# A recommendation tower on one core: the fields of a tile turned in one go, and other loads of the field pairs

**Trace summary.** How to read it: one execution, slowest core, us unless ns; L and a number is a source line. 1 busy time by engine, 2 the same in 40 slices (tenths; PEclk the granted TensorE clock), 3 DMA queues, 4 the chain that set the end, 5 groups by cost and what they waited for, 6 DMA issues and landing times.

```text
span 2313.3 us, 44294 instructions
## 1 busy us (share of the span) xinstructions
PE 2191.7 (95%) x9008; PEld 1657.4 (72%) x9008; DVE 1933.3 (84%) x5304; ACT 1785.2 (77%) x6415; POOL 1293.9 (56%) x1185
## 2 busy tenths in 40 slices
PE   0679999999999999999999999999999999999999
PEld 0457777777777777777777777777777777777765
DVE  1368889898898988888898889889888988988882
ACT  0368788788887888888788878878887888888884
POOL 7545655565665656566565656556555655654120
PEclk9999999999999999999999999999999999999989
DMA  3479889888998988899889888988898898888770
GB/s 90 103 171 191 185 181 193 188 182 184 194 190 179 192 189 184 180 196 191 180 185 192 189 177 189 195 187 181 190 191 181 185 195 188 184 183 188 160 129 1
DMA packets 179174, 405.44 MB, mean 175 GB/s; under 512 B 34653, under 2 KB 78601, under 8 KB 178105
## 3 DMA queue, kind: packets, MB, share of 16 engines
q0 software_dynamic: 94528, 257.06, 61.2%
q1 hardware_dynamic: 84374, 146.58, 22.0%
q10 hardware_dynamic: 84, 0.14, 0.0%
HBM read 124.88 MB, written 8.66 MB: 58 GB/s over the span
## 4 chain that ended last, share of the span: by engine, by line
PE 73%; DVE 8%; DMA 7%; issue 5%; POOL 4%; SPq 1%; ACT 1%; DVEq 1%; POOLq 0%; ACTq 0%
PE parts L939 19%; PE parts L941 19%; PE parts L940 19%; PE x_sum L903 13%; DVE lanes L823 3%; DMA rows<-tbl,idx 3%; POOL rows L404 3%; DMA lanes<-lanes 2%; DVE pairs L660 1%; ACT scaled L565 1%; DMA other<-spread_from 1%; PE turned L887 1%; PE parts L970 1%; DVE folded L719 1%; DVE rest_low L679 1%
## 5 line engine op out<-in xcount | busy, mean ns | idle before, releaser
L939 PE MATMUL parts<-w_high,x_high 128*128 128x512 f32 (+1 forms) x2560 | 1151.9, 450 | 23.5 <-DVE lanes L823 21.9
L823 DVE SCALAR_TENSOR_TENSOR lanes<-parts,dve_fields,lanes 128x128 f32<-128x128 f32 x3328 | 951.0, 342 | 163.3 <-PE parts L941 160.3
L565 ACT ACTIVATE lanes<-parts,act_fields 128x128 f32<-128x128 f32 x3072 | 876.7, 401 | 272.1 <-PE parts L941 223.0
L941 PE MATMUL parts<-w_high,x_low 128*128 128x512 f32 (+1 forms) x2560 | 991.0, 387 | 0.0
L940 PE MATMUL parts<-w_low,x_high 128*128 128x512 f32 (+1 forms) x2560 | 990.1, 387 | 0.0
L565 ACT ACTIVATE scaled<-parts,act_fields 128x128 f32<-128x128 f32 x3072 | 841.2, 416 | 125.6 <-PE parts L941 125.5
L404 POOL DMA_INDIRECT rows<-tbl,idx x650 | 804.9, 1238 | 198.2 <-issue 196.3
L939 PEld LDWEIGHTS parts<-w_high,x_high 128*128 128x128 f32 x2560 | 482.5, 188 | 213.9 <-issue 60.1
L432 POOL DMA_DIRECT2D lanes<-scaled x256 | 250.0, 977 | 660.3 <-ACT scaled L565 600.2
L940 PEld LDWEIGHTS parts<-w_low,x_high 128*128 128x128 f32 x2560 | 483.2, 189 | 170.8 <-issue 89.7
L941 PEld LDWEIGHTS parts<-w_high,x_low 128*128 128x128 f32 x2560 | 481.5, 188 | 96.7
(11 more groups left out here) (101 smaller groups left out, 669.6 us busy)
## 6 DMA issues: line engine op xcount, KB each, us to landing
lanes<-scaled POOLq DMA_DIRECT2D x256, 768.0 KB, 7.1
other<-spread_from SPq DMA_DIRECT2D x384, 234.0 KB
lanes<-lanes POOLq DMA_DIRECT2D x256, 192.0 KB, 8.6
one<-spread_from SPq DMA_DIRECT2D x64, 234.0 KB
rows<-tbl,idx POOLq DMA_INDIRECT x650
spread_from<-fields_t SPq DMA_DIRECT2D x64, 132.0 KB
other<-spread_from SPq DMA_DIRECT2D x64, 88.0 KB
rest<-rest SPq DMA_DIRECT2D x63, 70.0 KB
```

The costliest lines, as they stand in the source:

```text
L565: last_one = nc.scalar.activation(into, parts[:, g % BANKS, S2 * j:S2 * (j + 1)], ACT.Copy, scale=act_fields[:, m, i:i + 1])
L823: nc.vector.scalar_tensor_tensor(out=into, in0=part, scalar=scale, in1=into if made else b2_rows[:], op0=ALU.mult, op1=ALU.add).then_inc(t ...
L939: nc.tensor.matmul(into, high, w2_high[:, w], start=True, stop=False)
L941: nc.tensor.matmul(into, low, w2_high[:, w], start=False, stop=True).then_inc(parts_made, 1)
```

**Timings so far.**

| | us |
|---|---|
| median of the timed runs | 2307.98 |
| time of the profiled execution | 2315.33 |
| its span | 2313.3 |
| TensorE (PE) busy, in the span | 2191.7 (95%) |
| VectorE (DVE) busy | 1933.3 (84%) |
| ScalarE (ACT) busy | 1785.2 (77%) |
| GpSimd (POOL) busy | 1293.9 (56%) |
| PE waiting for the second copy into `fields` (L649), from 200 to 2200 us | 5.6, in 13 waits |
| PE waiting for VectorE's `lanes` (L823), from 200 to 2200 us | 8.6, in 16 waits |
| PE busy on L887 (turning), whole span | 40.0, 256 matmuls |

**Computes.**

```python
e = stack([tbl_f[ids[:, f]] for f in range(39)], axis=1)      # (2048, 39, 16), float32
def cin_layer(x0, xk, W, b):                                  # S = 128 outputs
    return relu(einsum('bhd,bmd,shm->bsd', xk, x0, W) + b)
x1 = cin_layer(e, e, W1, b1)                                  # W1 (128, 39, 39)
x2 = cin_layer(e, x1, W2, b2)                                 # W2 (128, 128, 39)
h = concatenate([x1.sum(-1), x2.sum(-1), dense_ctx], axis=1)  # 272 columns
h = relu(h @ W_top1 + b_top1)
h = relu(h @ W_top2 + b_top2)
y = h @ W_top3
```

**Patch.**

- The whole tile of fields, 624 values a sample, is turned as 5 blocks of up to 128 instead of 4 transposes for each of 4 quarters. The second copy into `fields` (rows 39 to 65) goes.
- `fields_t` holds a whole tile. It is written to DRAM once a tile, by 4 DMAs (two for the rows, two for a repetition of the first 17 fields), instead of once a quarter.
- A quarter loads two large `one` and three large `other` blocks, where it loaded one and six. Chunk c multiplies `one[c % 2]` with `other[c // 2]`. The remainder has 36 pairs and is loaded by 4 DMAs from DRAM, where 8 came from `fields_t`.
- The loads of the quarter 3 ahead stand before `copy_rest`; the write and the loads for quarter 0 of the next tile stand behind it, at quarter 1.
- In the head ScalarE makes `w2_high`, `w2_low` comes behind the copy of the fields, ScalarE issues two of the four writes and the remainder's loads of quarter 0, and the loads of quarters 0, 1 and 2 all stand before `copy_rest(1)`.

```diff
+ONES, OTHERS = 2, 3
+CHUNKS = ONES * OTHERS
...
-REST_AT = {(0, 9): (2, 0)}
+REST_AT = {(1, 1): (2, 0)}
...
+            def write_wrapped(eng):
+                again, more = divmod(WRAPPED * DIM, P)
+                eng.dma_start(rows_out[FLAT:FLAT + P * again, :].rearrange("(k p) b -> p k b", p=P),
+                          fields_t[:, 0:again, :]).then_inc(fields_out, 16)
+                eng.dma_start(rows_out[FLAT + P * again:FLAT + P * again + more, :],
+                          fields_t[0:more, again, :]).then_inc(fields_out, 16)
...
+            def write_fields(t, first=False):
+                sp.wait_ge(fields_t_kept, t + 1)
+                whole = BLOCKS_T - 1
+                sp.dma_start(rows_out[0:P * whole, :].rearrange("(k p) b -> p k b", p=P),
+                             fields_t[:, 0:whole, :]).then_inc(fields_out, 16)
+                sp.dma_start(rows_out[P * whole:FLAT, :], fields_t[0:LAST_ROWS, whole, :]).then_inc(fields_out, 16)
+                if not first:
+                    write_wrapped(sp)
...
-                sp.wait_ge(fields_t_kept, t * QUARTERS + (q + 1))
-                sp.dma_start(spread_from[p], fields_t[:, p, :]).then_inc(fields_out[p], 16)
-                spread_rest(p)
-                sp.wait_ge(fields_out[p], t * (16 * QUARTERS // 2) + 16 * (q // 2 + 1))
+                sp.wait_ge(fields_out, t * (16 * OUT_DMAS) + 16 * OUT_DMAS)
+                if nth not in (0, 1):
+                    sp.wait_ge(pairs_made, t * (QUARTERS * CHUNKS) + CHUNKS * (q - 1))
+                    sp.wait_ge(rest_made, t * QUARTERS + (q - 1))
...
+                if nth != 0:
+                    spread_rest(sp, q)
+                spread_one(0)
+                sp.dma_start(other[SHIFTED:P, p, 0:EXTRA_OTHERS, :], ...).then_inc(extra_spread[p], 16)
+                spread_other(0)
+                spread_one(1)
+                spread_other(1)
+                spread_other(2)
...
+            write_fields(0, first=True)
             for quarter in range(AHEAD):
-                if quarter == 2:
-                    copy_rest(1)
-                spread_fields(0, quarter)
+                spread_fields(0, quarter, nth=quarter)
+            copy_rest(1)
...
                 for q in range(QUARTERS):
+                    ahead = q + AHEAD
+                    if ahead < QUARTERS:
+                        spread_fields(t, ahead)
+                    elif ahead > QUARTERS and not last:
+                        spread_fields(t + 1, ahead - QUARTERS)
                     if not (last and q + 2 >= QUARTERS):
                         copy_rest(t * QUARTERS + (q + 2))
-                    if not (last and q + AHEAD >= QUARTERS):
-                        spread_fields(t + (q + AHEAD) // QUARTERS, (q + AHEAD) % QUARTERS)
+                    if ahead == QUARTERS and not last:
+                        wait_spread_read(t)
+                        write_fields(t + 1)
+                        spread_fields(t + 1, 0)
...
-                for d in range(QDIMS):
-                    last_one = nc.tensor.transpose(turned[0:XFIELDS, q % 2, P * d:P * (d + 1)],
-                                                   fields[:, :, QDIMS * q + d], ident[:])
+                for b in range(BLOCKS_T):
+                    n = min(P, FLAT - P * b)
+                    at = P * (b % QDIMS)
+                    last_one = nc.tensor.transpose(turned[0:n, b // QDIMS, at:at + P], flat[:, P * b:P * b + n], ident[:])
```

More of the change, by code:

```diff
@@ L28 @@
 SHIFTS = FIELDS // 2 + 1
+ONES, OTHERS = 2, 3
+CHUNKS = ONES * OTHERS
 CHUNK_SHIFTS = 3
-CHUNKS = SHIFTS // CHUNK_SHIFTS
 SHIFTED = CHUNK_SHIFTS * FIELDS
 EXTRA = P - SHIFTED
+EXTRA_OTHERS = 2
 K18, K19 = SHIFTS - 2, SHIFTS - 1
[L34 to L40, removed]
+REST_FIRST = [(EXTRA, FIELDS - K18 - EXTRA), (FIELDS - K18 + EXTRA, K18 - EXTRA + 1)]
+REST_RUNS = [(2, 2, EXTRA + 1, (EXTRA + 1 + K18) % FIELDS, FIELDS - K18 - EXTRA - 1),
+             (1, 2, EXTRA, EXTRA + K19, FIELDS - K19 - EXTRA + 1),
+             (2 * (FIELDS - K18 - EXTRA), 2, FIELDS - K18 + EXTRA, EXTRA, K18 - EXTRA + 1),
+             (2 * (FIELDS - K18 - EXTRA) + 1, 2, FIELDS - K18 + EXTRA, EXTRA + 1, K18 - EXTRA)]
+REST_PAIRS = 2 * sum(n for _, n in REST_FIRST)
 REST = REST_PAIRS + 1
 REST_ROWS = 3 * REST
-XFIELDS = 66
+WRAPPED = ONES * OTHERS * CHUNK_SHIFTS - 1
+SPREAD_ROWS = FIELDS + WRAPPED
+FLAT = FIELDS * DIM
+BLOCKS_T = -(-FLAT // P)
+LAST_ROWS = FLAT - P * (BLOCKS_T - 1)
+OUT_DMAS = 4
 GROUP = 4
@@ L118, in chunk_at, with one_first, other_first @@
     return {**two_ahead, **first_places}.get(here)
+def one_first(i):
+    return ONES - 1 - i
+def other_first(j, shift):
+    return 1 + CHUNKS * shift + ONES * j
 def chunk_runs(c):
-    runs = [(i, CHUNK_SHIFTS, 0, CHUNK_SHIFTS * c + i, FIELDS) for i in range(CHUNK_SHIFTS)]
-    if c < len(EXTRA_PARTNERS):
-        runs.append((SHIFTED, 1, 0, EXTRA_PARTNERS[c], EXTRA))
+    i, j = c % ONES, c // ONES
+    runs = [(u, CHUNK_SHIFTS, one_first(i), other_first(j, u), FIELDS) for u in range(CHUNK_SHIFTS)]
+    if j < EXTRA_OTHERS:
+        runs.append((SHIFTED, 1, one_first(i), other_first(j, CHUNK_SHIFTS), EXTRA))
     return runs
@@ L155, in dlrm_tower @@
         rows = sb("rows", [P, FIELDS, DIM])
-        fields = sb("fields", [P, XFIELDS, DIM])
+        fields = sb("fields", [P, FIELDS, DIM])
         act_fields = sb("act_fields", [P, FIELDS, DIM])
         dve_fields = sb("dve_fields", [P, FIELDS, DIM])
-        fields_t = sb("fields_t", [XFIELDS, 2, QCOLS])
-        one = sb("one", [P, 2, QCOLS], f32r)[:].bitcast(f32)
-        other = sb("other", [P, 2, CHUNKS, QCOLS], f32r)[:].bitcast(f32)
+        fields_t = sb("fields_t", [P, BLOCKS_T, P])
+        one = sb("one", [P, 2, ONES, QCOLS], f32r)[:].bitcast(f32)
+        other = sb("other", [P, 2, OTHERS, QCOLS], f32r)[:].bitcast(f32)
+        dense3 = sb("dense3", [3 * DENSE, BATCH], f32r)
         rest_one = sb("rest_one", [REST, 2, QCOLS])
@@ L206, in dlrm_tower @@
         p1_low = top_parts[:, before_last:2 * before_last]
-        dense_parts = top_parts[0:3 * DENSE, 2 * before_last:2 * before_last + BATCH]
+        dense_parts = dense3[:]
         wt1_dense_parts = rest[0:3 * DENSE, :]
         wt1_whole = wt1_sb[:].rearrange("p c n -> p (c n)")
-        wt1_high = one.rearrange("p a n -> p (a n)").bitcast(f32r)
-        wt1_low = top_parts[:, 2 * before_last + BATCH:2 * before_last + BATCH + 2 * H1]
+        one_parts = one.rearrange("p a i n -> p (a i n)").bitcast(f32r)
+        wt1_high = one_parts[:, 0:2 * H1]
+        wt1_low = one_parts[:, 2 * H1:4 * H1]
         wt2_whole = wt2_sb[:].rearrange("p c n -> p (c n)")
@@ L250, in dlrm_tower @@
         fields_t_kept = sem("fields_t_kept")
-        fields_out = [sem(f"fields_out_{p}") for p in range(2)]
-        one_spread = [sem(f"one_spread_{p}") for p in range(2)]
-        other_spread = [[sem(f"other_spread_{p}_{c}") for c in range(CHUNKS)] for p in range(2)]
+        fields_out = sem("fields_out")
+        spread_begun = sem("spread_begun")
+        spread_read = sem("spread_read")
+        one_spread = [[sem(f"one_spread_{p}_{i}") for i in range(ONES)] for p in range(2)]
+        other_spread = [[sem(f"other_spread_{p}_{j}") for j in range(OTHERS)] for p in range(2)]
+        extra_spread = [sem(f"extra_spread_{p}") for p in range(2)]
         rest_spread = [sem(f"rest_spread_{p}") for p in range(2)]
@@ L295, in dlrm_tower, with from_dram, spread_rest @@
         USES = CHUNKS + 1
-        REST_COPIES = 16 * 2 * len(REST_RUNS)
+        REST_COPIES = 16 * 2 * len(REST_FIRST)
         TOP_LOADS = 7
+        rows_out = spread_from.rearrange("f d b -> (f d) b")
+        def from_dram(q, first, *steps):
+            at = spread_from[first:first + 1, QDIMS * q:QDIMS * q + 1, :]
+            return bass.AP(tensor=at.tensor, offset=at.offset, ap=[*steps, [1, QCOLS]])
+        def write_wrapped(eng):
[4 more added lines that the diff above has]
+                          fields_t[0:more, again, :]).then_inc(fields_out, 16)
+        def spread_rest(eng, q):
+            p, at, row = q % 2, 0, DIM * P
+            for m, n in REST_FIRST:
+                partner = (m + K18) % FIELDS
+                eng.dma_start(rest_one[at:at + 2 * n, p, :],
+                              from_dram(q, m, [row, n], [0, 2])).then_inc(rest_spread[p], 16)
+                eng.dma_start(rest_other[at:at + 2 * n, p, :],
+                              from_dram(q, partner, [row, n], [row, 2])).then_inc(rest_spread[p], 16)
+                at += 2 * n
         block = ctx.enter_context(nc.Block())
@@ L322, in _ @@
             sp.dma_start(bt2_sb[:], bt2).then_inc(top_loaded, 16)
[L324 to L336, removed]
@@ L338, in spread_fields @@
-            def spread_fields(t, q):
-                sp.wait_ge(fields_t_kept, t * QUARTERS + (q + 1))
-                p = q % 2
-                sp.dma_start(spread_from[p], fields_t[:, p, :]).then_inc(fields_out[p], 16)
-                spread_rest(p)
```

(118 more changed lines are left out.)

**Estimate beforehand.** The prediction took TensorE to bound the steady part. Savings of 15 (turning), 6 (copy waits), 11.5 (stall and low clock) and 4 us (head), about 36 us, gave 2272 us, between 2257 and 2293.

**Effect.** Slower: a run takes 4.8% more time than it did.

The kernel after takes 2419.77 us, the median of 4 runs (2408.53 to 2435.46), beside 2309.82 us before (the median of 4 runs, one more than the 3 behind 2307.98 us): a ratio of 1.0483 (95% interval 1.0414 to 1.0551). The forecast was 2272 us, and faster.

What follows compares the result with a forecast made beforehand.

Steps and rivals of the forecast that it cites:

- The failed step: Steady part: TensorE, busy 132.40 of 134 us, sets the pace, so only what leaves its stream saves time.
- The rival that was named: Whole-tile write delays next tile's quarter 0 loads; VectorE waits 4 us in 15 tiles, about 2332 us; slower: chance 0.07.
- Turning, 15 us over the whole run: TensorE's stream: transpose delays fall from 22.4 us (64 times 0.35) to 7 us (16 times about 0.45), saving 15 us.
- The waits for the second copy of the fields, 5.6 us: Steady part: TensorE's 5.6 us of waits for that copy go with it, counted as 6 us in the sum.
- The 10.4 us stall of the first tile behind quarter 2's loads: Head: earlier loads remove TensorE's stall before 126.28, 10 us, plus some 1.5 us of low-clock matmuls; 11.5 us together.
- The way to the first product of the second layer, 4 us: Head: five large loads instead of seven, nothing between write and loads, bring the product, at 90.35 before, 4 us earlier.

**Why the prediction was wrong.**

**Main cause.** The change makes the remainder 36 pairs and one row of ones, 37 rows, where it was 35. The copies of these rows inside SBUF then run on one DMA engine instead of seven: a pair of copies has 2 completion packets instead of 14, and takes 11.3 us instead of 3.6 us in the head. In the 14 steady tiles TensorE waited 61.5 us for them and 38.0 us for VectorE's sums (`lanes`), as VectorE itself waited 51.0 us for loads of field pairs on the same queue, and the matmuls behind the longer waits ran at the lower clock: TensorE was busy for 39 us more there than with the rows padded to 42. With the rows padded to 42, the changed kernel took 2272.4 us instead of 2419.8 us; padded to 41, again a prime, it took 2473.8 us.

**The failed step** is the assumption that TensorE still sets the pace of the steady part after the change, so that there "only what leaves TensorE's stream counts", with a late write of the whole tile as the one way to the other side. The remainder's growth by two rows was put at nothing, without a reason. In its place the runs showed the remainder's copies, and loads behind them, setting the pace: a tile took 142.1 us instead of 133.5 us, and 132.7 us once the copies had 42 rows. The two rows add 6% to a small copy by its bytes, and their number takes six of its seven engines away.

**What made it dear.** In the old order and arrangement, 37 rows alone cost 27 us (2338.9 against 2311.4 us), none of it a wait of TensorE for the copy behind 200 us. The new order puts one copy a tile behind the loads of two quarters, which stand back to back in the queue; putting the copy in front again there, with 37 rows kept, gave 70 of the 147 us back, and with 42 rows it gave nothing (2269 against 2272 us, intervals of the ratios 0.9803 to 0.9858 and 0.9808 to 0.9868). So the order was dear only through the one-engine copies, and of the 147 us about 70 are the lateness of that copy. The other 77 us remained with the copy in front, and 58 us of them lie in the 14 tiles: 34 us of waits for `lanes` beyond those with 42 rows, 4.5 us for the copy, and 19 us of busy time, at a granted clock of 0.99 instead of 1.00.

**The rival that was named** was a late write of the whole tile, with VectorE waiting for quarter 0 of each next tile at a cost that would give 2332 us. The sign was right, and its symptom came nearly as named: in the 14 steady tiles VectorE waited 51.0 us for quarter 0's loads, 3.6 us a tile where 4 were named. But the size of the write was not the cause. In the kernel with 42 rows, with the same write and the same loads, the line of VectorE's product of the remainder reads

```profile
L754 DVE TENSOR_TENSOR rest_pairs<-rest_one,rest_other x64: 670/673/684, 66.6 to 2118.1; 42x512 f32<-42x512 f32 x64
its engine sat idle before it (us, times) until:
  DMA rest_other<-spread_from: 7.8, 1
```

that is, one wait, in the head, and for the large loads too VectorE does not wait behind 200 us. The write, which stands right behind a pair of copies in the queue, is in time in all 15 tiles once they have 42 rows: SyncE waited 52.9 us for it in 14 tiles, where it was 81.3 us with 37 rows.

**The terms of the sum** can be read from the kernel with 42 rows, whose profiled span is 2266.7 us, 46.6 us below before; the medians of the timed runs are 39 us apart.

- Turning, 15 us over the whole run: right. A group of five delays the stream by 0.47 us, against 0.35 us for each of four groups of four; over 14 tiles that is 13 us.
- The waits for the second copy of the fields, 5.6 us: gone. But TensorE's waits for the last products of `pairs` grew by more than that, from 9.3 us (18 waits) to 17.0 us (14 waits) in the same 14 tiles. That was not foreseen. With 0.8 us less of waits for `lanes` this makes 13 + 5.6 + 0.8 - 7.7 = 11.7 us, and the 14 tiles took 132.7 instead of 133.5 us each, 11.9 us together.
- The 10.4 us stall of the first tile behind quarter 2's loads: gone, as forecast, with the low clock after it. The first tile took 135.4 instead of 152.9 us, 17 us against the 11.5 forecast. About 2.4 us of the rest are 12 matmuls at its beginning, which in the kernel before started 0.43 us apart and here 0.23.
- The way to the first product of the second layer, 4 us: it was 11.4 us. 7.2 us of it came from ahead of the first transpose, at 53.72 instead of 60.89 us. They lie mostly in two gathers (below), and the forecast had no term for the move of `w2_high`. Between the transpose and the product it was 4.3 us, about the 4 forecast, but TensorE's 3.9 us wait for the remainder's copy, which the forecast did not name, went there too.
- The end of the run, behind the beginning of the last tile: 5.7 us shorter, and no gain of the change that is shown, as the kernel before with 37 rows, whose end has the same code, also ended 4.4 us sooner than the profiled execution of before.

The forecast of 2272 us is met by this kernel, but partly by luck: the steady part gave 12 us where 21 were forecast, and the head and the first tile 29 us where 15.5 were. And this is not what the change as written does.

**What to carry to other kernels.**

Look at the row count of every DMA that a change touches, above all where it grows by a pad or a bias row: in the changed kernel 37, 41 and 42 rows gave 1, 1 and 14 engines by the completion packets, and 2420, 2474 and 2272 us; in the kernel before, 35 and 37 rows gave 7 and 1, and 2311 and 2339 us. A DMA that has slack in one order may have none in another, so a new order and a new row count are to be read together. When an engine waits for a small DMA, count its completion packets (packets less rows) in a window where its queue carries nothing else, before blaming the queue or the bandwidth. And look past the engine that waits: here part of TensorE's waits were put down to VectorE, which was itself waiting for loads.

**What the runs showed of the hardware.**

Two long element-wise operations of VectorE on 128x4992 values in the head held up the issue of gathers by GpSimd. Before, all engines, timeline:

```profile
12.05 2.76 DVE L775 CAST w_high<-lanes 128x4992 fp32r<-128x4992 f32 x1 [9.04 <-DMA lanes<-w_t]
12.25 3.38 POOL L404 DMA_INDIRECT rows<-tbl,idx  x1 [0.30 <-issue]
14.85 5.36 DVE L777 TENSOR_TENSOR w_low<-lanes,w_high 128x4992 fp32r<-128x4992 f32 x1
15.93 5.08 POOL L404 DMA_INDIRECT rows<-tbl,idx  x1 [0.30 <-issue]
```

The other gathers before the first transpose take about 0.94 us to issue. With 42 rows, where ScalarE makes `w2_high` and `w2_low` comes behind the gathers, the same place reads

```profile
12.02 0.94 POOL L483 DMA_INDIRECT rows<-tbl,idx  x1 [0.30 <-issue]
12.24 4.36 ACT L585 ACTIVATE w_high<-lanes 128x4992 fp32r<-128x4992 f32 x1 [10.20 <-DMA lanes<-w_t]
13.27 0.95 POOL L483 DMA_INDIRECT rows<-tbl,idx  x1 [0.30 <-issue]
...
53.49 5.37 DVE L870 TENSOR_TENSOR w_low<-lanes,w_high 128x4992 fp32r<-128x4992 f32 x1
...
54.35 5.37 POOL L483 DMA_INDIRECT rows<-tbl,idx  x1 [0.70 <-POOL idx L501]
```

ScalarE's operation of the same size leaves the gathers at 0.94 us, and VectorE's subtraction, moved, holds up the gather that it now meets (5.37 us), where the issue of the second tile's gathers is not on the path. Before, the two long gathers cost (3.38 - 0.94) + (5.08 - 0.94) = 6.6 us of the 7.2 us by which the first transpose came earlier. That is read from the two traces; no run moved these operations alone.
